# A selective-scan block: state terms added by accumulating DMAs, and a third state group on VectorE

### Which function is being tuned?

```python
def selective_scan(xc, delta, A, Bm, Cm, D_skip):        # d: 256 channels, s: 16 states
    dA = exp(delta[..., None] * A)
    dBx = (delta * xc)[..., None] * Bm[:, :, None, :]
    # per token t:  h = dA_t * h + dBx_t ;  y_t[d] = sum over s of h[d, s] * C_t[s]
    return y + D_skip * xc

def attn(x):
    x_in, z = split(x @ W_in + b_in)                     # 256 and 256 columns
    x_conv = silu(causal_conv4(x_in) + conv_b)
    Bm, Cm = split(x_conv @ W_xp + b_xp)                 # 16 and 16 columns
    delta = softplus(x_conv @ W_dt + b_dt)
    y = selective_scan(x_conv, delta, -exp(A_log), Bm, Cm, D_skip)
    return alpha_beta_layernorm(x + (y * silu(z)) @ W_out + b_out)

x = x + layernorm(attn(layernorm(x)))
x = x + layernorm(fake_fp8(layernorm(x)) @ fake_fp8(weight).T + bias)   # one scale per tensor
```

### What was edited?

GpSimd's additions of `term` into `acc` are replaced by DMAs that GpSimd issues with an add as their write operation, one of 128 x 1024 values (512 KB) for each unit but the first two scaled ones of a pair. `acc` becomes twice as large: it keeps both states of a group apart, ScalarE writes the terms of the first scaled group straight into it, and the closing sum adds the two halves and `acc_d` in two additions per sequence instead of one. The groups of VectorE become 3, 6 and 7 instead of 3 and 7. The additions come 4 instead of 5 units behind. The gate product is written over its input, so `yg` goes. The step tables get new places.

```diff
@@ -55,14 +55,14 @@
 EXP_LN_TABLE = 6
 SILU_TABLE = 18
 
-LAG_T, LAG_C, LAG_A = 2, 3, 5
+LAG_T, LAG_C, LAG_A = 2, 3, 4
 LEAD = 3
 DECAY_LEAD = 1
 DECAYS, DIAGS, STATES, TERMS = 2, 4, 4, 4
-DIRECT = (3, 7)
+DIRECT = (3, 6, 7)
 SCALED_G = tuple(g for g in range(DS // SG) if g not in DIRECT)
 SCALED_N = PAIR * len(SCALED_G)
-SUMS = PAIR + 2 * (SCALED_N - PAIR)
+ADDS = SCALED_N // PAIR - 1
 DIRECTS = 2 * TC * PAIR * len(DIRECT)
 LAG_D = 2
 
@@ -79,15 +79,15 @@
 
 
 
-POOL_STEPS = dict(front_root=(0,), front_residual=(21,), front_u=(25,), back_gate=(9,), back_affine=(20,),
-                  back_sum=(25,), sum_states=(7,), back_root=(16, 22, 27))
-ACT_STEPS = dict(back_h2T=(47,), front_xin=(4, 9), silu_table=(21,), front_silu=(21, 22, 23), exp_table=(23,),
-                 front_norm=(14,), front_xnT=(23,), front_dt=(29, 30), front_exp=(35,), front_log=(36,),
-                 front_uT=(42, 46), back_norms=(31, 39, 45))
-PE_STEPS = dict(front_in=(3, 6, 15, 21), front_transpose=(23,), front_dt=(24, 29), front_bc=(37,),
-                front_ut=(40, 42), back_y=(13, 16), back_out=(20,), back_transpose=(45,))
-DVE_STEPS = dict(front_stats=(1,), front_shift=(2,), front_low=(19,), front_bc=(25,), front_delta=(24,),
-                 back_y=(8, 10), back_norms=(11, 13, 17, 21, 24, 27, 27), back_amax=(31,))
+POOL_STEPS = dict(front_root=(3,), front_residual=(24,), front_u=(25,), back_gate=(11,), back_affine=(21,),
+                  back_sum=(25,), sum_states=(6,), back_root=(13, 22, 27))
+ACT_STEPS = dict(back_h2T=(47,), front_xin=(8, 9), silu_table=(21,), front_silu=(21, 22, 23), exp_table=(23,),
+                 front_norm=(14,), front_xnT=(23,), front_dt=(29, 30), front_exp=(35,), front_log=(37,),
+                 front_uT=(42, 46), back_norms=(32, 40, 45))
+PE_STEPS = dict(front_in=(0, 6, 15, 21), front_transpose=(23,), front_dt=(24, 28), front_bc=(37,),
+                front_ut=(40, 41), back_y=(12, 14), back_out=(19,), back_transpose=(45,))
+DVE_STEPS = dict(front_stats=(1,), front_shift=(1,), front_low=(19,), front_bc=(25,), front_delta=(24,),
+                 back_y=(8, 9), back_norms=(12, 13, 17, 21, 24, 27, 27), back_amax=(31,))
 
 
 def due(steps, name, at):
@@ -130,11 +130,6 @@
 def turn(groups, n):
 
     return PAIR * groups.index(n // PAIR) + n % PAIR
-
-
-def sums(j):
-
-    return j + 1 if j < PAIR else PAIR + 2 * (j - PAIR + 1)
 
 
 def directs(j, s, c):
@@ -213,13 +208,12 @@
         diag = sb("diag", [P, DIAGS, TC, SG, P])
         state = sb("state", [P, STATES, HALVES, SG, L])
         term = sb("term", [P, TERMS, TC, SG, DI])
-        acc = sb("acc", [P, 2, PAIR, TC, DI])
+        acc = sb("acc", [P, 2, PAIR, TC, SG, DI])
         acc_d = sb("acc_d", [P, 2, PAIR, TC, DI])
         ysumT = sb("ysumT", [P, CH, DI])
 
 
         yv = sb("yv", [P, HALVES, TOK])
-        yg = sb("yg", [P, HALVES, TOK])
         res = sb("res", [P, CH * DM])
         nrm = sb("nrm", [P, CH * DM])
         bst = sb("bst", [P, CH, 6])
@@ -315,7 +309,8 @@
         scan_done = sem("scan_done")
         hT_ready = sem("hT_ready")
         term_ready = sem("term_ready")
-        sum_done = sem("sum_done")
+        sum_done = [sem("sum_done_first"), sem("sum_done_second")]
+        ysum_part = sem("ysum_part")
         direct_done = sem("direct_done")
 
         ysum_ready = sem("ysum_ready")
@@ -511,28 +506,30 @@
                 if g in DIRECT:
                     return
                 j = turn(SCALED_G, n)
+                if j < PAIR:
+                    return
                 pool.wait_ge(term_ready, nth(pr, TC * SCALED_N, TC * (j + 1)))
-                a, new = acc[:, par, b, :, :], term[:, j % TERMS, :, :, :]
-                if j < PAIR:
-                    nc.gpsimd.tensor_tensor(a, new[:, :, 0, :], new[:, :, 1, :], ALU.add).then_inc(sum_done, 1)
-                    return
-                pool.wait_ge(sum_done, nth(pr, SUMS, sums(j - PAIR)))
-                nc.gpsimd.tensor_tensor(a, a, new[:, :, 0, :], ALU.add).then_inc(sum_done, 1)
-                pool.wait_ge(sum_done, nth(pr, SUMS, sums(j) - 1))
-                nc.gpsimd.tensor_tensor(a, a, new[:, :, 1, :], ALU.add).then_inc(sum_done, 1)
+                k = j // PAIR - 1
+                if k or pr.after(1):
+                    pool.wait_ge(sum_done[b], nth(pr, 16 * ADDS, 16 * k))
+                pool.sem_inc(pool_waited, 1)
+                pool.dma_start(acc[:, par, b, :, :, :], term[:, j % TERMS, :, :, :], accum_op=ALU.add)\
+                    .then_inc(sum_done[b], 16)
 
             def sum_states(pr, par):
 
-                pool.wait_ge(sum_done, nth(pr, SUMS, SUMS))
                 pool.wait_ge(direct_done, nth(pr, DIRECTS, DIRECTS))
                 for b in range(PAIR):
-                    nc.gpsimd.tensor_tensor(ysumT[:, TC * b:TC * b + TC, :], acc[:, par, b, :, :],
-                                            acc_d[:, par, b, :, :], ALU.add).then_inc(ysum_ready, 1)
+                    total = ysumT[:, TC * b:TC * b + TC, :]
+                    pool.wait_ge(sum_done[b], nth(pr, 16 * ADDS, 16 * ADDS))
+                    nc.gpsimd.tensor_tensor(total, acc[:, par, b, :, 0, :], acc[:, par, b, :, 1, :], ALU.add).then_inc(ysum_part, 1)
+                    pool.wait_ge(ysum_part, nth(pr, PAIR, b + 1))
+                    nc.gpsimd.tensor_tensor(total, total, acc_d[:, par, b, :, :], ALU.add).then_inc(ysum_ready, 1)
 
             def back_gate(pr, par):
 
                 pool.wait_ge(y_ready, nth(pr, 2, 2))
-                nc.gpsimd.tensor_tensor(yg[:, :, :], yv[:, :, :], sz[:, par, :, :], ALU.mult).then_inc(gated, 1)
+                nc.gpsimd.tensor_tensor(yv[:, :, :], yv[:, :, :], sz[:, par, :, :], ALU.mult).then_inc(gated, 1)
 
             def back_affine(pr):
 
@@ -755,15 +752,18 @@
                 if g in DIRECT:
                     return
                 j = turn(SCALED_G, n)
-                if c == 0:
+                if c == 0 and j >= PAIR:
                     old = trailing(pr, par, j, TERMS, SCALED_N)
+                    if old and old[2] < PAIR:
+                        old = trailing(*old, TERMS, SCALED_N)
                     if old:
-                        act.wait_ge(sum_done, nth(old[0], SUMS, sums(old[2])))
+                        act.wait_ge(sum_done[old[2] % PAIR], nth(old[0], 16 * ADDS, 16 * (old[2] // PAIR)))
                 if j == 0 and c == 0:
                     act.wait_ge(bc_ready, nth(pr, 3, 3))
                 act.wait_ge(hT_ready, nth(pr, 2 * UNITS, 2 * n + c + 1))
                 for s in range(SG):
-                    last = nc.scalar.activation(term[:, j % TERMS, c, s, :], hT[:, c, DI * s:DI * s + DI], ACT.Copy,
+                    into = acc[:, par, b, c, s, :] if j < PAIR else term[:, j % TERMS, c, s, :]
+                    last = nc.scalar.activation(into, hT[:, c, DI * s:DI * s + DI], ACT.Copy,
                                                 scale=Ct[:, par, TC * b + c, SG * g + s:SG * g + s + 1])
                 last.then_inc(term_ready, 1)
 
@@ -1026,7 +1026,7 @@
                 bank_free(back_read, pr, 2)
                 for j in range(CH):
                     for h in range(HALVES):
-                        last = nc.tensor.matmul(back_bank(pr, 2)[:, DM * j:DM * j + DM], yg[:, h, P * j:P * j + P],
+                        last = nc.tensor.matmul(back_bank(pr, 2)[:, DM * j:DM * j + DM], yv[:, h, P * j:P * j + P],
                                                 w_out[:, h, :], start=(h == 0), stop=(h == HALVES - 1))
                 last.then_inc(back_full, 1)
 
@@ -1231,7 +1231,7 @@
 
             def back_gate(pr, par):
                 dve.wait_ge(y_ready, nth(pr, 2, 2))
-                nc.vector.tensor_tensor(yg[:, :, :], yv[:, :, :], sz[:, par, :, :], ALU.mult).then_inc(gated, 1)
+                nc.vector.tensor_tensor(yv[:, :, :], yv[:, :, :], sz[:, par, :, :], ALU.mult).then_inc(gated, 1)
 
             def b_wait(pr, k):
 
@@ -1417,11 +1417,13 @@
 
             for n in range(UNITS - LAG_D, UNITS):
                 add_direct(last_pair, 1, n)
-            dve.wait_ge(sum_done, nth(last_pair, SUMS, SUMS))
             dve.wait_ge(direct_done, nth(last_pair, DIRECTS, DIRECTS))
             for b in range(PAIR):
-                nc.vector.tensor_tensor(ysumT[:, TC * b:TC * b + TC, :], acc[:, 1, b, :, :],
-                                        acc_d[:, 1, b, :, :], ALU.add).then_inc(ysum_ready, 1)
+                total = ysumT[:, TC * b:TC * b + TC, :]
+                dve.wait_ge(sum_done[b], nth(last_pair, 16 * ADDS, 16 * ADDS))
+                nc.vector.tensor_tensor(total, acc[:, 1, b, :, 0, :], acc[:, 1, b, :, 1, :], ALU.add).then_inc(ysum_part, 1)
+                dve.wait_ge(ysum_part, nth(last_pair, PAIR, b + 1))
+                nc.vector.tensor_tensor(total, total, acc_d[:, 1, b, :, :], ALU.add).then_inc(ysum_ready, 1)
             for h in range(HALVES):
                 back_y(last_pair, 1, h)
             back_gate(last_pair, 1)
```

### What does the profiler show before the change?

One profiled execution on the slowest core, in us unless ns is written; L12 is line 12 of the kernel. 1 busy time (PEld: TensorE's weight loads), 2 busy tenths in 40 slices (PEclk: granted clock), 3 DMA queues, 4 the chain that ended last, 5 costly groups with the idle time before them and its releaser, 6 DMA issues.

```text
span 656.1 us, 10499 instructions
## 1 busy us (share of the span) xinstructions
PE 551.1 (84%) x2893; PEld 422.3 (64%) x2893; DVE 497.8 (76%) x935; ACT 463.9 (71%) x949; POOL 447.1 (68%) x431
## 2 busy tenths in 40 slices
PE   4979899998899879987999889988998897861471
PEld 3567687877677767866687767766777786651120
DVE  4036689699877967698769886898779797974695
ACT  2457986888689875988598858886797975832264
POOL 3043667688769778689768956987797969771264
PEclk9979999999999889999999889999999899897555
DMA  7000000000000000000000000000000000000012
GB/s 203 21 1 0 1 1 1 1 1 1 1 1 1 2 2 0 0 0 1 0 0 1 0 2 1 0 0 1 0 0 1 0 1 1 1 1 0 0 49 80
DMA packets 9970, 6.29 MB, mean 10 GB/s; under 512 B 2625, under 2 KB 8897, under 8 KB 9921
## 3 DMA queue, kind: packets, MB, share of 16 engines
q1 hardware_dynamic: 9920, 5.78, 3.3%
HBM read 3.68 MB, written 2.10 MB: 9 GB/s over the span
## 4 chain that ended last, share of the span: by engine, by line
issue 25%; DVE 25%; POOL 23%; PE 18%; ACT 7%; POOLq 1%; DVEq 1%; DMA 0%; ACTq 0%
DVE state L1200 10%; POOL acc L520 6%; PE drive L995 6%; POOL diag L505 4%; POOL yg L535 3%; ACT term L766 2%; PE bbank L1029 2%; PE hT L1011 2%; PE fbank L938 2%; POOL ysumT L529 2%; POOL u L493 2%; DVE bst L1243 2%; DVE acc_d L1220 2%; POOL bstd L555 2%; POOL acc L522 2%
## 5 line engine op out<-in xcount | busy, mean ns | idle before, releaser
L1200 DVE TENSOR_TENSOR_SCAN state<-decay,drive 128x512 f32<-128x512 f32 x256 | 298.4, 1203 | 47.0 <-PE drive L995 46.1
L995 PE MATMUL drive<-diag,uT 128*128 128x256 f32 x1024 | 254.8, 394 | 1.6 <-DVE state L1200 0.8
L995 PEld LDWEIGHTS drive<-diag,uT 128*128 128x128 f32 x1024 | 193.8, 199 | 28.8 <-issue 3.3
L748 ACT ACTIVATE decay<-delta,a_neg 128x510 f32<-128x510 f32 x256 | 171.1, 734 | 9.6 <-DVE state L1200 4.4
L1011 PE MATMUL hT<-ident,state 128*128 128x128 f32 x1024 | 144.6, 278 | 27.8 <-ACT term L766 14.3
L766 ACT ACTIVATE term<-hT,Ct 128x256 f32<-128x256 f32 x384 | 152.5, 486 | 9.4 <-PE hT L1011 5.2
L1011 PEld LDWEIGHTS hT<-ident,state 128*128 128x128 f32 x1024 | 117.8, 143 | 62.0 <-ACT term L766 29.6
L522 POOL TENSOR_TENSOR acc<-acc,term 128x512 f32<-128x512 f32 x80 | 101.7, 1272 | 6.3
L505 POOL TENSOR_SCALAR_AFFINE_SELECT diag<-Bt 128x512 f32<-128x512 f32 x128 | 81.6, 638 | 33.5 <-PE drive L995 17.2
L520 POOL TENSOR_TENSOR acc<-acc,term 128x512 f32<-128x512 f32 x80 | 102.0, 1275 | 0.0
L938 PE MATMUL fbank<-xnT,w_tap 128*128 128x512 f32 x112 | 50.4, 591 | 0.0
(11 more groups left out here) (169 smaller groups left out, 659.4 us busy)
## 6 DMA issues: line engine op xcount, KB each, us to landing
out_dram<-state SPq DMA_DIRECT2D x8, 256.0 KB, 2.2
x_all<-in_L_attn_x_dram SPq DMA_DIRECT2D x2, 256.0 KB, 4.8
state<-in_L_attn_conv_w_dram SPq DMA_DIRECT2D x1, 512.0 KB, 6.3
w_in<-in_L_attn_W_in_dram SPq DMA_DIRECT2D x1, 256.0 KB, 3.3
w_dt<-in_L_attn_W_dt_dram SPq DMA_DIRECT2D x1, 256.0 KB, 4.7
w_out<-in_L_attn_W_out_dram SPq DMA_DIRECT2D x1, 128.0 KB, 3.9
w_ffn<-in_L_ffn_weight_dram SPq DMA_DIRECT2D x1, 64.0 KB, 2.7
bout_r<-in_L_attn_b_out_dram SPq DMA_DIRECT2D x1, 64.0 KB, 3.6
```

The source lines that it names most:

```text
L748: last = nc.scalar.activation(decay[:, g % DECAYS, h, :, s, 1:], delta[:, par, h, :, 1:], ACT.Exp, scale=a_neg[:, h, SG * g + s:SG * g + s ...
L995: last = nc.tensor.matmul(dst[:, :, P * c:P * c + P], uT[:, par, TC * b + c, P * h:P * h + P], diag[:, n % DIAGS, c, :, :], start=True, st ...
L1200: nc.vector.tensor_tensor_scan(state[:, n % STATES, h, :, :].rearrange("p s t -> p (s t)"), decay[:, g % DECAYS, h, b, :, :].rearrange("p ...
```

### How long did it take before?

| | |
|---|---|
| runs of the kernel, us | 661.93, 655.20, 659.03; median 659.03 |
| the profiled execution, us | 657.88 |
| its span, us | 656.1 |
| busy, share of the span: PE, PEld, DVE, ACT, POOL | 84%, 64%, 76%, 71%, 68% |
| granted TensorE clock, mean of the span | 0.932 |
| bytes moved by DMA | 6.29 MB |
| chain that ended last, by engine | issue 25%, DVE 25%, POOL 23%, PE 18%, ACT 7% |

### Faster or slower?

Change in run time: -2.8%.

The changed kernel takes 638.87 us (637.69 to 639.77) against 658.14 us (655.20 to 661.93) for the kernel before in the same comparison: ratio 0.9719, 95% interval 0.9676 to 0.9761. The profiled execution took 639.14 us with a span of 637.4 us, against 657.88 and 656.1 before.

The account below looks back on a forecast made before the run. TensorE was taken as nearest to its limit, 62.8 of 68.7 us per pair. From 659 us, 11 us (1.5 per pair over seven and a half pairs) and 1 us at the end gave 647 us, range 631 to 665.

Parts of the forecast that it names:

- What bounds the kernel: Steady part: TensorE nearest to its limit, 62.8 of 68.7 us per pair; only about 5.9 us per pair can be won.
- The size of the gain per pair: Steady part: 1.5 us per pair from earlier sums, gates, diagonals and transpose bank; 11 us over seven and a half pairs.
- a quarter of TensorE's slack: Steady part: the expected share of the about 5.9 us per pair that TensorE is not busy, 1.5 us per pair.
- GpSimd's work removed: GpSimd per pair: loses 20 additions of 1.27 us, 25.4 us; gains two closing additions, 2.5 us, and eight DMA issues.
- Most of the freed GpSimd time is idle time gained: GpSimd, steady part: freed time mostly becomes idle; its benefit is earlier sums, gates and diagonals, and an earlier-freed transpose bank.
- VectorE's added load: VectorE per pair: the third direct group adds eight operations of 0.47 us, +3.8 us, to about 60.3 us.
- The price of the DMAs: GpSimd: eight issues per pair, unpriced, cost more than before only above 2.9 us each; a 6.3 us landing fits 8.6 us.
- the rival: Transpose bank: VectorE holds it over two direct groups, or transfers land late; net 2 us a pair, 674 us; slower 0.19.
- The end: After the last pair: a 2.4 us wait for GpSimd's last additions goes, against two more VectorE additions; 1 us won.

### Why was the prediction right in its direction and too small in its size?

**The main cause.** The gain comes from two parts together: the new step places and the DMAs. With the places alone the kernel took 646.73 us (ratio 0.9836). With the DMAs alone it took 662.31 us (1.0076), no gain. With both, and VectorE's groups as before, it took 636.31 us (0.9682). The places shorten the waits of TensorE's matmuls: for ScalarE's scaled terms from 14.3 to 4.8 us, for its copy `uT` of the transposed input from 16.5 to 11.1, for VectorE's direct terms from 11.6 to 7.6. They make `u`, which GpSimd computes, the longest wait in the pairs: 18.6 us with the places alone. The DMAs take GpSimd's additions out of its list ahead of `u` and out of VectorE's way, and that wait becomes 4.8 us. Which of the places or the shorter lag matters was not separated.

**The range and direction.** 647 us with 631 to 665 was forecast; 638.87 was measured. The gain forecast was 12 us, that of the medians 19.3.

**What bounds the kernel: held.** The forecast had TensorE nearest to its limit. It was busy 65.8 of 72 us before and 67.2 after, and stayed the busiest engine. Of the 18.7 us that the span lost, 10.2 are idle time of its matmuls (105.0 to 94.8 us); 8.5 are their busy time, 551.1 to 542.6 us for the same 2893 matmuls, which the forecast took as fixed.

Part of the busy time is the clock. Before, the granted clock fell to 0.50 (1.2 GHz) for some 3 us from 226 and from 240 us, and again so every 140 us. Eight products into `drive` took 3.57 us in such a fall and 1.89 outside it. TensorE had idled 1.07 us up to 223.5 and 2.75 us up to 238.7, though an idle of 2.76 us up to 309.9 was followed by no fall. After, from 180 to 540 us, it was 1.00 in every stretch of 10 us. The clock alone is not the cause. With the new places alone it fell about as much as before, yet the matmuls were busy for 545.5 us and the kernel took 646.73. With the old places kept, and the DMAs and the third group in, it fell half as much, and that kernel took 650.89 us. What the DMAs win at the new places may in part be the clock: without them it fell once a pair, behind the 3.0 us waits for `u`. How much that is was not separated.

**The size of the gain per pair: mis-sized.** It said "a quarter of TensorE's slack", 1.5 us per pair; 2.8 us were measured (68.7 to 65.9). The step that failed: it gave the whole gain to relief of GpSimd and put the new step tables at nothing, without a reason. Those alone are worth 11 to 12 us, and the relief alone was worth nothing. The quarter was a guess, so that the time came out in the range is in part luck.

**GpSimd's work removed: miscounted by a little.** The forecast took 20 additions a pair away. The two that formed the first sum of each sequence went too (16 in the run, 20.4 us), so it was 22, and an issue could have cost 3.2 us before GpSimd did more than it had done, not 2.9.

**"Most of the freed GpSimd time is idle time gained": true with the old places, false with the new.** With the old places the DMAs freed 132 us of GpSimd (447.1 to 314.9) and the kernel was 0.8% slower; why was not settled. With the new places the same step took the ratio from 0.9836 to 0.9682 with two direct groups, and from 1.0007 to 0.9719 with three.

**VectorE's added load: mis-sized.** The forecast added 3.8 us per pair, 30 us in all. The direct terms did grow by 27.2 us (53.9 to 81.1). VectorE's busy time grew by only 7.0 us, 497.8 to 504.8, since other instructions of it became 20.2 us shorter. They had been held up by GpSimd. Before, the minimum with SOFTPLUS_LINEAR (`dt_e`) had a median of 1.64 us and the first shift of the norms 1.02 us; after, 0.68 and 0.16. The shift had run beside one of GpSimd's additions of `term`. The minimum had run beside GpSimd's multiplication of the norm, which is still there after, but at another moment. With GpSimd's additions put back and all else as after, VectorE's busy time was 522.4 us, and the kernel took 656.60 us. At the new places with two groups, the DMAs took VectorE's busy time from 498.1 to 480.9 us.

That the delay comes from GpSimd working at the same moment is shown by two kernels like the changed one but with idle work on GpSimd, 95 us each. Ten additions per pair, written to a tile nobody reads, made it 670.51 us; twenty memsets in the same places made it 659.84 us. `delta` (two input tensors) took 1.77 us where it started beside such an addition, and 1.20 beside memsets. The Trainium skill, "SBUF — State Buffer", section "Who interferes with whom", states this split: a VectorE instruction with two SBUF inputs contends with a GpSimd instruction that reads SBUF and not with one that only writes. The same section says that a VectorE instruction in a 2-port mode, which tensor_scalar can enter, contends with GpSimd, and that the second to start waits for the whole of the first. The traces agree. `delta` took 1.77 and 1.96 against 1.20 us beside a GpSimd addition and was unchanged beside memsets. The one-input `dt_e` took 1.64 against 0.68 us where it started just behind GpSimd's multiplication of the norm, in the kernel before and in the one with memsets. So work on GpSimd costs VectorE also by moving what meets what: with the spare additions the 128 x 4 shift took 1.23 us beside a DMA issue and a diagonal build, not beside an addition.

How the cost of GpSimd's work divides between its order (later `u`) and this hold-up is not settled. Of 31.6 us lost with the additions 21.0 stay with the memsets; but the memsets still lengthen VectorE by 12.3 us and add semaphore steps of 0.15 us, so 21.0 is not all order.

**The price of the DMAs: inside its bound.** The forecast could only give a bound, that an issue must stay under 2.9 us of GpSimd. It took 0.94 us, and the data landed in 4.5 us, inside the some 8.6 us (two units) between two adds to one accumulator. GpSimd waited for landings 11.8 us in all and TensorE showed no wait for them. The landing that the forecast took as nearest was a 512 KB load of 6.3 us. The Trainium skill, "DMA: Bandwidth & Descriptors", section "Anatomy of one DMA — SWDGE (gpsimd) path", gives the fit 2.0 us plus bytes / 436e3, an estimate of 3.2 us for 512 KB. This trace shows 4.5 us for an accumulating one, and the measurement decides.

**The third group and the rival: the wait came, but was nearly paid back.** The forecast counted the third group as a load on VectorE, and at the end as what does away with a wait for GpSimd's last additions. Its strongest rival was that VectorE, reading two direct groups in a row, holds the transpose bank, 2 us a pair net, and the kernel ends at 674 us (outside its own range). At the new places with the DMAs the group takes TensorE's waits for VectorE's direct terms from 7.0 to 19.1 us, 1.5 us a pair: the rival's wait is real. But the waits for `uT` and `term` fell by 3.9 and 2.2 us, and the kernel took 638.87 us with three groups and 636.31 with two; the intervals of the ratios overlap. So the group bought nothing there. With the old places and the DMAs it did help (662.31 to 650.89 us). With GpSimd adding and the new places it hurt (646.73 to 656.60 us).

**The end: wrong sign.** The forecast had 1 us won after the last scan. From the last scan to the first product of the last pair's back stage it became 1.8 us longer (10.5 to 12.3). The 2.4 us wait for GpSimd's last additions went, as forecast. But four units of direct terms in a row, for which TensorE and VectorE take turns on the one transpose bank, and two more additions take longer than that.

### What carries over to other kernels?

Cost the reordering in a diff as a part of its own, by the waits of the busiest engine: here it was worth 1.6% alone, and it made the relief of another engine pay, which alone was worth nothing. When work leaves GpSimd, look at the durations of VectorE's instructions beside it, the small ones too; a 0.16 us instruction that took 1.0 us is lost time, and it shows as a longer instruction, not as a wait. Look also at what ran beside them, since moved work changes that. Test parts of a tuned change two ways, alone and left out: the third group gave 11 us in one setting, cost 10 in another and gave nothing in the final one.

### What did the runs show of the hardware?

- Issuing a 512 KB accumulating DMA kept GpSimd for 0.94 us on average (0.84 to 1.22), and it landed after 4.5 us (median; 4.4 to 6.5), SBUF to SBUF.
- A GpSimd instruction behind an issue is recorded as longer: the diagonal build has a median of 0.63 us and took 0.96 there (mean 0.64 us before, 0.72 after). About 0.3 us of it overlaps the record of the issue (issue to 280.26 us, build from 279.96 in the kernel with memsets).
- An addition of 128 x 512 on GpSimd took 2.13 us instead of 1.27 when VectorE's 128 x 1024 maximum (`delta`) had started before it, and `delta` took 1.96 us instead of 1.20 when an addition had. In both cases the one that started second was longer.
- VectorE's 128 x 1024 minimum with one input tensor took 1.64 us instead of 0.68 when it started 0.2 us after a 128 x 512 multiplication on GpSimd.
